# Second expert weights loaded in the attention steps, and a turned tile table read four entries at a time

### Which function is being tuned?

```python
def gate(x, gate_w, gate_b):                 # -> weights and indices of K = 2 experts a token
    scores = softmax(einsum('td,ed->te', x, gate_w))
    ...
def expert_ffn(x, W1, B1, W3, B3, W2, B2):   # D = 192, I = 96, E = 8
    h1 = jnp.einsum('td,edh->teh', x, W1) + B1
    h3 = jnp.einsum('td,edh->teh', x, W3) + B3
    g = swiglu(h1 * h3)
    return jnp.einsum('tei,eid->ted', g, W2) + B2
routed = jnp.einsum('ted,te->td', per_expert, combine)
out = routed + shared_ffn(xt, Ws1, Bs1, Ws3, Bs3, Ws2, Bs2)
h = h + out
```

### What was edited?

The second weights `w2e` get a fixed place in memory behind the split first weights, in the space of `qk` and of the staging rows, and are loaded on SyncE's queue: experts 0 to 5 in the last attention step that has a front part, experts 6 and 7 two steps later, each without the padding columns. The tile table is turned by a TensorE transpose to four partitions (two rows of starts, two of columns; the tiles along the free axis), and SyncE and TensorE read four neighbouring entries with one call, SyncE once in four tiles, TensorE once in two pairs. Two semaphores for the pad stores become one.

```diff
...
     p.tile_of = p.consts[:, 2 * SE + NSLOT:2 * SE + NSLOT + 1]
-    p.tab, p.pad_row = sb("m_tab", [128, 2 * NSLOT], I32), sb("m_pad_row", [128, SE], I32)
+    p.tab, p.pad_row = sb("m_tab", [2 * NSLOT, 128], I32), sb("m_pad_row", [128, SE], I32)
     early = nc.sbuf_base
...
     turned = nc.sbuf_base
+    assert turned == early + 4 * (3 * QKV + 3 * HEADS * RELW + 2 * HEADS * ROWS)
+    p.w2e = p.at("m_w2e", [INNER + 1, ECOL], F32, 4 * ECOL)
     p.turned = sb("m_turned", [128, 4 * ROWS])
...
     PITCH = HEADS * REL + SEQ
+    TAB_STEPS = 10
     rel_d = nc.dram_tensor("rel_d", (4 * TILES * SEQ * (PITCH - 1) + PITCH,), F32, kind="Internal").ap()
...
         pool_set_up, nm_done = sem("a_pool_set_up"), sem("a_nm_done")
-        tab_done, pad_out, static_out, xhi_done, xw_done, tab_steps = [sem("m_" + n) for n in (
-            "tab_done pad_out static_out xhi_done xw_done tab_steps").split()]
+        tab_done, pad_out, tab_turned, xhi_done, xw_done, tab_steps, w2_in = [sem("m_" + n) for n in (
+            "tab_done pad_out tab_turned xhi_done xw_done tab_steps w2_in").split()]
         we_in = [sem(f"m_we_in{k}") for k in range(4)]
...
                     load_experts(3)
+                    load_second(slice(0, 6))
                 if i == STEPS:
...
                         load_experts(c)
+                if i == STEPS + 1:
+                    sp.wait_ge(xw_done, 7)
+                    load_second(slice(6, EXPERTS))
                 if ra:
...
                     sp.dma_start(there, T[name][:, SHW + 384 * c:SHW + 384 * c + 384]).then_inc(we_in[c % 4], 16)
+
+            def load_second(e):
+                for p in (slice(0, INNER), slice(INNER, INNER + 1)):
+                    sp.dma_start(places.w2e[p, :].rearrange("p (e c) -> p e c", e=EXPERTS)[:, e, 0:D],
+                                 T["w2e"][p, e, :]).then_inc(w2_in, 16)
 
...
             sp.wait_ge(scat, 16 * NSLOT * TILES * STEPS)
-            sp.wait_ge(static_out, 48)
-            sp.wait_ge(pad_out, 16 * SE)
+            sp.wait_ge(pad_out, 16 * (SE + 1 + NSLOT))
+            sp.wait_ge(w2_in, 64)
 
...
             program(pe, step, first)
+            pe.wait_ge(tab_steps, TAB_STEPS)
+            pe.transpose(lg[0:2 * NSLOT, 0, 0:128], off[:, :], ident[:, :]).then_inc(tab_turned, 1)
 
...
                 if i == 4:
-                    act.dma_start(out[ROUTED:, :], T["pads"][:, 0:D]).then_inc(static_out, 16)
+                    act.dma_start(out[ROUTED:, :], T["pads"][:, 0:D]).then_inc(pad_out, 16)
                     for slot in range(NSLOT):
                         at = slot * SLOT_ROWS + EXPERTS * REGION
-                        act.dma_start(pay[at:at + EXPERTS * 128, :], T["pads"][EXPERTS * 128:, :]).then_inc(static_out, 16)
+                        act.dma_start(pay[at:at + EXPERTS * 128, :], T["pads"][EXPERTS * 128:, :]).then_inc(pad_out, 16)
                 if front:
...
 
-                link = Steps(dve, tab_steps).link
+                chain = Steps(dve, tab_steps)
+                link = chain.link
                 dve.wait_ge(rank_free, STEPS)
...
                 link(dve.tensor_reduce(off[:, 0:NSLOT], end[:, :, :], AX.X, ALU.add))
-                link(dve.tensor_scalar(off[:, NSLOT:], off[:, NSLOT:], float(EXPERTS - 1), 384.0, ALU.min, ALU.mult))
-                dve.tensor_tensor(places.tab[:, 0:NSLOT], off[:, 0:NSLOT], places.row_of, ALU.add)
-                link(dve.tensor_copy(places.tab[:, NSLOT:], off[:, NSLOT:]))
-                dve.sem_inc(tab_done, 1)
+                dve.tensor_scalar(off[:, NSLOT:], off[:, NSLOT:], float(EXPERTS - 1), 384.0, ALU.min, ALU.mult)
+                link(dve.tensor_tensor(off[:, 0:NSLOT], off[:, 0:NSLOT], places.row_of, ALU.add))
+                assert chain.k == TAB_STEPS
+                dve.wait_ge(tab_turned, 1)
+                dve.tensor_copy(places.tab[:, :], lg[0:2 * NSLOT, 0, 0:128]).then_inc(tab_done, 1)
 
...
     PL = 2 * RING
+    GROUP = 4
+    assert NT % GROUP == 0
     with ExitStack() as ctx:
...
         we_hi, we_lo, we_low, we_tail = places.we_hi, places.we_lo, places.we_low, places.we_tail
-        w2e = sb("m_w2e", [97, ECOL])
-        ident, tab = places.ident, places.tab
+        w2e, ident, tab = places.w2e, places.ident, places.tab
         pl = sb("m_pl", [128, PL, PW])
...
         EZ, EM, EG, EY = 0, 2, 6, 7
-        (w2_in, ready, zt_done, zhi_done, zlo_done, main_done, h1_done, e_prod,
+        (ready, zt_done, zhi_done, zlo_done, main_done, h1_done, e_prod,
          xg_done, sg_done, g_done, gt_done, gts_done, y_done, e_ys, dve_steps) = [sem("m_" + n) for n in (
-            "w2_in ready zt_done zhi_done zlo_done main_done h1_done e_prod "
+            "ready zt_done zhi_done zlo_done main_done h1_done e_prod "
             "xg_done sg_done g_done gt_done gts_done y_done e_ys dve_steps").split()]
...
                     sp.wait_ge(added[q % RING], 32 * (q // RING))
-                i, slot = n % NT, n // NT
-                row = sp.value_load(tab[i:i + 1, slot:slot + 1], min_val=0, max_val=NSLOT * SLOT_ROWS - 128)
-                sp.dma_start(pl[:, n % PL, :], pay[bass.ds(row, 128), :]).then_inc(pl_in[q % RING], 16)
+                if n % GROUP == 0:
+                    _, rows = nc.values_load_multi_w_load_instructions(
+                        tab[n // NT:n // NT + 1, n % NT:n % NT + GROUP], engines=[mybir.EngineType.SP], min_val=0,
+                        max_val=NSLOT * SLOT_ROWS - 128)
+                sp.dma_start(pl[:, n % PL, :], pay[bass.ds(rows[n % GROUP], 128), :]).then_inc(pl_in[q % RING], 16)
 
...
 
-                for n in (2 * q, 2 * q + 1):
-                    i, slot = n % NT, n // NT
-                    columns[n] = pe.value_load(tab[i:i + 1, NSLOT + slot:NSLOT + slot + 1])
+                n = 2 * q
+                if n % GROUP == 0:
+                    at = NSLOT + n // NT
+                    _, values = nc.values_load_multi_w_load_instructions(tab[at:at + 1, n % NT:n % NT + GROUP],
+                                                                         engines=[mybir.EngineType.PE], min_val=0, max_val=384 * (EXPERTS - 1),
+                                                                         skip_runtime_bounds_check_because="clamped in the table")
+                    for k, value in enumerate(values):
+                        columns[n + k] = value
 
...
 
-            pe.wait_ge(w2_in, 16)
             pe.wait_ge(ready, 2)
...
         def _(act):
-            act.dma_start(w2e[:, :], T["w2e"]).then_inc(w2_in, 16)
-
             def e_high(q):
...
     w2e = np.concatenate([F["W2"], F["B2"][:, None]], 1)
-    L["w2e"] = np.pad(w2e, ((0, 0), (0, 0), (0, 384 - D))).transpose(1, 0, 2).reshape(INNER + 1, -1)
+    L["w2e"] = w2e.transpose(1, 0, 2)
     p = np.arange(128)
...
```

### Where does the old version spend its time?

How to read it: one execution, slowest core, us unless ns; L and a number is a source line. 1 busy time by engine, 2 the same in 40 slices (tenths; PEclk the granted TensorE clock), 3 DMA queues, 4 the chain that set the end, 5 groups by cost and what they waited for, 6 DMA issues and landing times. The chain is left out here.

```text
span 1897.7 us, 36580 instructions
## 1 busy us (share of the span) xinstructions
PE 1688.6 (89%) x11985; PEld 1575.3 (83%) x11985; DVE 1247.4 (66%) x3748; ACT 939.1 (49%) x1912; POOL 677.6 (36%) x664
## 2 busy tenths in 40 slices
PE   7999589999999999999999999999986118988996
PEld 5999589999999999999999999999986016666664
DVE  5677266767777777777777777777777305555553
ACT  1335345555555555556555555555544005555553
POOL 0235212133323222223332322222332206777776
PEclk9999799999999999999999999999997559999998
DMA  7764221242222222222222222222232315766765
GB/s 270 251 218 152 68 70 39 57 140 64 72 68 68 56 59 71 74 71 65 64 71 68 68 57 58 71 74 71 59 92 73 118 38 84 111 109 109 117 111 67
DMA packets 199118, 171.67 MB, mean 90 GB/s; under 512 B 88375, under 2 KB 186137, under 8 KB 198169
## 3 DMA queue, kind: packets, MB, share of 16 engines
q1 hardware_dynamic: 160856, 125.23, 24.2%
q0 software_dynamic: 28512, 33.33, 10.1%
q10 hardware_dynamic: 9570, 10.78, 1.7%
HBM read 92.92 MB, written 70.52 MB: 86 GB/s over the span
## 5 line engine op out<-in xcount | busy, mean ns | idle before, releaser
L1646 POOL DMA_INDIRECT out<-m_ys,m_pl x152 | 236.9, 1558 | 159.2 <-ACT m_ys L1632 129.8
L900 ACT ACTIVATE qk<-fr 128x384 f32<-128x384 f32 x276 | 135.1, 492 | 143.2 <-PE fr L700 138.7
L1067 POOL DMA_INDIRECT m_pay<-pz,idx x138 | 136.8, 991 | 142.3 <-issue 138.8
L1046 POOL TENSOR_TENSOR rstd<-ve,mhalf 128x3 f32<-128x3 f32 x46 | 41.3, 898 | 392.0 <-DVE ve L1128 392.0
L411 PE MATMUL acc<-wk,xb 128*128 128x194 f32 x784 | 146.0, 342 | 8.7 <-DMA xb<-in_xw 7.6
L750 PE MATMUL bk<-wo,o_hi 96*128 96x384 f32 x483 | 143.5, 360 | 0.0
L411 PEld LDWEIGHTS acc<-wk,xb 128*128 128x128 f32 x784 | 133.9, 197 | 9.5 <-DMA xb<-in_xw 7.8
L1370 DVE SCALAR_TENSOR_TENSOR logit<-lg,pos 32x256 f32<-32x256 f32 x276 | 115.8, 420 | 39.3 <-DMA pos<-rel_d 24.1
L1535 PE MATMUL m_pm<-ident,m_pl 128*128 128x128 f32 x304 | 48.8, 285 | 102.2 <-DMA m_w2e<-in_w2e 71.7
L737 PEld LDWEIGHTS bk<-bd,v 128*96 128x96 f32 x1104 | 129.7, 165 | 12.1 <-DVE bd L1159 6.3
L737 PE MATMUL bk<-bd,v 128*96 128x128 f32 x1104 | 134.0, 275 | 6.1 <-DVE bd L1159 6.0
(11 more groups left out here) (299 smaller groups left out, 4970.1 us busy)
## 6 DMA issues: line engine op xcount, KB each, us to landing
xb<-in_xw SPq DMA_DIRECT2D x49, 512.0 KB, 4.6
m_pl<-m_pay SPq DMA_DIRECT2D x152, 130.0 KB
rel_d<-relp SPq DMA_DIRECT2D x69, 252.0 KB
qk<-qk SPq DMA_DIRECT2D x276, 48.0 KB, 1.8
pos<-rel_d SPq DMA_DIRECT2D x69, 128.0 KB, 4.7
h<-hs SPq DMA_DIRECT2D x23, 288.0 KB, 3.6
hres<-hs SPq DMA_DIRECT2D x23, 288.0 KB, 3.1
out<-hres SPq DMA_DIRECT2D x23, 288.0 KB, 2.9
```

Of the source, the lines that this page charges most:

```text
L900: act.activation(out, inp, func, **kw).then_inc(front_free, 1)
L1067: pool.indirect_dma_start(pay[:, :], bass.IndirectOffsetOnAxis(ap=idx[:, t, slot:slot + 1], axis=0), pz[:, u, t, :], None).then_inc(scat, 16)
L1646: pool.indirect_dma_start(out[:, :], bass.IndirectOffsetOnAxis(ap=pl[:, n % PL, IDX:IDX + 1].bitcast(U32), axis=0), ys[:, n % YS, :], None ...
```

### What were the times without the change?

| what | before |
|---|---|
| profiled execution: its own time | 1899.87 us |
| its span | 1897.7 us |
| PE busy, whole span | 1688.6 us (89%) |
| DVE / ACT / POOL busy | 66% / 49% / 36% |
| 1504 to 1557 us: PE busy, granted clock, DMA share | 0.04 us, 0.50, 0.21 |
| 1620 to 1660 us: PE busy of 40.00 us, granted clock, DMA share | 35.85 us, 1.00, 0.71 |
| POOL adds to `out` (L1646) | 152, 1558 ns each |

### What was predicted before the run?

The prediction took TensorE as the limit: waiting for one transfer at the expert phase's start, then 4.15 us a pair. Sum: 1899.3 - 47.5 - 13 + 0.5 = 1839.3 us; predicted 1839, range 1828 to 1853.

### Did it help?

New time over old: 0.9609, so faster.

The changed kernel takes 1823.76 us (median of 4 runs, 1820.6 to 1829.86), beside 1899.16 us (median of 4) for the kernel before on the same chip: a ratio of 0.9609, 95% interval 0.958 to 0.9638, so 75 us less. The prediction was 1839 us, the range 1828 to 1853: the direction was right, the gain too small.

The account below looks back on a forecast made before the run.

Parts of the forecast that it names:

- the term for the steady state: Expert phase, TensorE's 4.15 us pair: reading four values every second pair saves about 0.17 us a pair, about 13 us over 76.
- The opening: Start of the expert phase: TensorE no longer waits for the second weights, pair 0 at about 1509.5, removing about 47.5 us.
- the transfer moves to where its memory is dead: Second weights, 1164 KB, load during the attention steps, so the expert phase opens once two payload tiles are there; about 47.5 us.
- GpSimd does not become the limit before TensorE has gained 0.45 us a pair: Expert phase: GpSimd needs 2 x (1.55 + 0.30) = 3.70 us a pair, against TensorE's 4.15 us.
- The table's transpose and evacuation cost 0.5 us: Ahead of the pad stores: an added TensorE transpose and an evacuation cost about 0.5 us.
- The way to the other side: TensorE's 38 reads of four each stall 1.6 us longer, giving back 61 us, ending about 1913; chance of slower 0.02.

### Why was the prediction right in direction and too small in size?

The prediction said that the kernel gains 60 us, mostly because the load of the second weights no longer holds up the start of the expert phase. It gained 75 us, 1899.16 to 1823.76. What failed is the term for the steady state: 13 us were put down where 21 came. The two main causes, with their shares: the old transfer of the second weights, one transfer of 97 rows that ran on one DMA engine of sixteen, kept TensorE idle for 53 us (with it put back alone the kernel took 1875.58 us, 52 us more); and TensorE's two table reads and address instructions in each pair made it the limit at 4.15 us a pair (with these put back alone the kernel took 1847.05 us, 23 us more). With both gone, GpSimd's adds, two in 3.72 us, are the limit (with half of them left out the kernel took 1787.28 us).

- **The opening: 47.5 us.** Right in size. TensorE started 4.2 us into the phase instead of 52.9, and the first add came 49.4 us earlier. The remaining 1.9 us: 1.2 are a first tile that was there sooner than assumed, 2.8 us after the first issue, where 3.5 us, two issues and a read of four had been taken; 0.7 lie between the first turn and the first add (17.0 us before, 16.4 after).
- **Why the opening gets short: the transfer moves to where its memory is dead.** The wait did go, but the move was not needed for it. With the new shape loaded at the old time, at the start of the expert phase, the kernel took 1828.0 us, and TensorE's wait was ended by the payload tiles. So splitting 97 rows into 96 and 1 and leaving the padding out bring the 52 us by themselves, all but some 4 us that are near the spread between runs. The prediction took the length of the old transfer as given; that its size is right does not bear out its reason. What would have told it was in the trace of before: a DMA share of 0.06, one engine of sixteen, in the last 12 us of TensorE's wait. The bytes were halved too; at that one engine's 26 GB/s half of them would still take more than 20 us, an estimate, where the new transfer's packets, up to 22 at once, were through in 3.4 us. So the number of engines counts. Neither a transfer of 96 padded rows nor the old shape loaded early was run, and the latter may have been enough as well.
- **The steady state: 0.17 us a pair, 13 us.** This is the step that failed. GpSimd's adds show 314.9 us before and 293.7 us after, 21.2 us or 0.28 us a pair, and this is only what GpSimd let through: TensorE's pair fell from 4.15 us to 3.10 us behind a wait, and to 3.40 us on average with half of the adds left out. The term was too small for two reasons. First, the two reads were sized by the idle time of 0.41 us that the profile gives ahead of the turn. That idle time is counted from the modelled end of the last product; from start to start the reads took 0.75 - 0.17 = 0.58 us. Second, the diff gives a range for the values read, and leaves out the check against it, and the prediction passed over both. Nor did it put a price on the smaller gaps ahead of the tiles' first products: 37.6 us in 149 gaps of the weight loads before, one gap of 0.9 us after. With the range, the address work ahead of every product shrinks (28 instructions a pair besides the products to 10.5, the reads among them); with the range alone and two single reads the kernel took 1828.52 us, with the reads of four alone and no range 1824.16 us, with neither 1847.05 us, with both 1823.76 us. Each is enough to reach GpSimd's pace, so their gains do not add.
- **GpSimd does not become the limit before TensorE has gained 0.45 us a pair.** The bound was right, and it was reached: two adds take 3.72 us, GpSimd waited 10 times in 152 adds, and with half of the adds the time fell to 1787.28 us. The prediction treated as a distant floor what became the pace.
- **The table's transpose and evacuation cost 0.5 us.** No cost: from the same store in the last attention steps to the start of the expert phase it is 156.8 us before (1347.31 to 1504.10) and 156.4 us after (1344.65 to 1501.03).
- **Rest.** The forecast of 1839.3 us was 15.5 us too high: 8.2 from the steady state, 1.9 from the opening, 0.5 from the transpose, 3.1 that lie ahead of the expert phase (2.7 of them before anything changed), and some 1.8 between the profiled executions and the medians. The 2.7 and the 1.8 us are no work of the change; the changed kernel's runs spread over 9 us.
- **The way to the other side, a read of four that stalls much longer than two reads,** did not occur: it costs about 0.25 us.

### What carries over to other kernels?

When an engine waits long for one transfer, look at the DMA share of just that stretch before moving the transfer: here a share near 1/16 went with packets one after another, and a split of the rows (96 + 1 instead of 97), with the padding left out, cured it where it stood. When addresses come from registers, give the range of the value and count the instructions between matrix products; size their cost from start to start of neighbouring products, not by the idle time that the profile prints. And take the next limit's pace (here 2 x 1.86 us on GpSimd) as the forecast as soon as two savings together may reach it; here the whole stretch came to 3.89 us a pair, as GpSimd still had to wait now and then.

### What did the runs show of the hardware that was not expected?

TensorE's granted clock fell in the changed kernel, in the steady state, where it had been 1.00 before. Its busy time and clock in stretches of 10 us, after:

```profile
1670.00:1680.00 10.00, 6.73 (x45) 6.40 (x44) 4.76 (x15) 4.94 (x14) 8.17 (x7) 1.00 0.62 85
1680.00:1690.00 10.00, 7.12 (x41) 6.52 (x40) 4.71 (x14) 4.81 (x13) 8.48 (x6) 0.89 0.73 128
1690.00:1700.00 10.00, 9.69 (x48) 9.31 (x48) 4.68 (x14) 4.71 (x14) 5.77 (x5) 0.77 0.51 91
1700.00:1710.00 10.00, 9.65 (x62) 9.09 (x61) 7.04 (x21) 6.15 (x19) 8.48 (x6) 1.00 0.71 110
```

The columns are TensorE, its weight loads, VectorE, ScalarE and GpSimd busy, then the granted clock. TensorE is busy for 67 to 71% of two stretches, as it waits for tiles, then part of the time is granted at the lower level (1.2 of 2.4 GHz); for some pairs it is then slower than GpSimd, and GpSimd has to wait:

```profile
1692.32 1.55 POOL L1667 DMA_INDIRECT out<-m_ys,m_pl  x1 [1.35 <-ACT m_ys L1653]
...
1698.00 1.55 POOL L1667 DMA_INDIRECT out<-m_ys,m_pl  x1 [2.27 <-ACT m_ys L1653]
```

After the first add, nine such waits come to 44.0 - 30.8 = 13.2 us, of which 2.7 are the usual 0.30 us each, and 151 steps of 1.86 us would be 280.9 us where 293.7 were measured. Between 1505 and 1800 us the mean granted clock was 0.95 in the changed kernel, 0.94 with single reads and the range (first to last add 299.5 us), and 0.99 without the range (289.7 us), where the address work kept TensorE near GpSimd's pace and it seldom waited; with half of the adds it was 1.00 in the steady state. So a faster TensorE in front of the same limit seems to lose some of its gain to its own clock. That the waits cause the lower clock is argued from these rows and not shown: no run changed the waits alone.

The Trainium skill ("DMA: Bandwidth & Descriptors", section "Latency and other measured facts") gives about 600 ns as the least time of a `tensor_load`, a read into registers. The records of TensorE's queue here show less, and the measurement decides: of the 152 reads of a single value before, the median lasts 0.31 us, and the next instruction starts 0.37 us after the read; the 38 reads of four values after last 0.33 us. Between products two single reads showed as 0.58 us and one read of four values as about 0.25 us, so a part of each was hidden behind products already queued.
